# One-hots of the scatter sums built by ScalarE in two steps, row numbers copied three groups ahead

### Which function is being tuned?

```python
# value pass (layer 0): alpha is the weight of an edge and head
val_e = v_r[etype, src]
hmsg = segment_sum(alpha[..., None] * val_e, seg, num_segments=s)
...
# message pass (layer 2): the product with W is split into a node part, gathered, and an edge part
msgs = silu(concatenate([node_features[source], edge_features], -1) @ W + b)
out = segment_sum(msgs, target, num_segments=N)
...
# relation pass (layer 3)
msg = all_h[src, rel]
agg = segment_sum(msg, dst, num_segments=N)
```

### What was edited?

In the three passes the one-hot of a group leaves VectorE. ScalarE makes it in two steps: four Abs instructions (one per step of 128 edges, with the target as bias) write |target - n| to a new tile `apart`, and one Relu over the group turns it into max(0, 1 - |target - n|), which is 1 where the two agree and 0 elsewhere. ScalarE waits for its own Abs through a semaphore, and ahead of the Relu for the sums that read the one-hot's buffer before. In the value and relation passes the copies of row numbers, which stood alone on ScalarE, are now made three groups ahead, and the first three before the loop; the message pass had them three ahead already. TensorE waits for ScalarE's one-hot in place of VectorE's.

```diff
--- before.py
+++ after.py
@@ -1051,6 +1051,8 @@
 
         got = sb("got", [P, WAYS, GW, max(table_row, row)])
         hot = sb("hot", [P, WAYS, GW, P])
+        apart = sb("apart", [P, 2, GW, P])
+        s_apart, s_hot = sem("apart_s"), sem("hot_s")
         p_sum = ctx.enter_context(nc.psum_tensor(f"{name}_sum", [P, 2, GW, 512], fp32))
         s_staged, s_go, s_ready, s_summed, s_added = (sem(n) for n in ("staged", "go", "ready", "summed", "added"))
         s_zero = sem("zero")
@@ -1081,14 +1083,35 @@
                     act.wait_ge(s_got[g], turn * (16 * GW))
                 nc.scalar.activation(at[:, g, :], numbers[:, ds(kk * GW, GW)], ACT.Copy).then_inc(s_staged, 1)
 
-            grouped(act, groups, stage, ways=WAYS)
+            def one_hot(kk, way, turn):
+                for q in range(GW):
+                    ins = nc.scalar.activation(apart[:, way % 2, q, :], k.window_iota[:, 0, :], ACT.Abs,
+                                               bias=k.place[:, ds(kk * GW + q, 1)], scale=-1.0)
+                ins.then_inc(s_apart, 1)
+                act.wait_ge(s_apart, kk + 1)
+                if after(kk, WAYS):
+
+                    act.wait_ge(s_summed, (kk - (WAYS - 1)) * GW)
+                nc.scalar.activation(hot[:, way, :, :], apart[:, way % 2, :, :], ACT.Relu, bias=1.0, scale=-1.0).then_inc(s_hot, 1)
+
+            for kk in range(WAYS - 1):
+                stage(kk, kk, 0)
+
+            def both(kk, way, turn):
+                if before(kk, groups - (WAYS - 1)):
+                    stage(kk + (WAYS - 1), (way - 1) % WAYS, turn + (way > 0))
+                one_hot(kk, way, turn)
+
+            grouped(act, groups, both, last=WAYS, ways=WAYS)
 
         @block.tensor
         def _(pe):
             def sums(kk, way, turn):
                 g = way % 2
 
-                pe.wait_ge(s_ready, kk + 1)
+                pe.wait_ge(s_hot, kk + 1)
+                if weights is not None:
+                    pe.wait_ge(s_ready, kk + 1)
                 if weights is None:
                     pe.wait_ge(s_got[way], turn * (16 * GW) + 16 * GW)
                 if after(kk, 2):
@@ -1109,11 +1132,6 @@
             dve.wait_ge(s_zero, 1)
 
             def ready(kk, way, turn):
-                if after(kk, WAYS):
-
-                    dve.wait_ge(s_summed, (kk - (WAYS - 1)) * GW)
-                ins = v.tensor_tensor(hot[:, way, :, :], k.window_iota[:],
-                                      col(k.place[:, ds(kk * GW, GW)], P), ALU.is_equal)
                 if weights is not None:
 
                     dve.wait_ge(s_got[way], turn * (16 * GW) + 16 * GW)
@@ -1124,7 +1142,7 @@
                         heads_of = got[:, way, q, 0:D].rearrange("p (h d) -> p h d", d=hd)
                         factor = weights[:, ds(kk * GW + q, 1), 0:heads].squeeze(1).unsqueeze(2).to_broadcast([P, heads, hd])
                         ins = v.tensor_tensor(heads_of, heads_of, factor, ALU.mult)
-                ins.then_inc(s_ready, 1)
+                    ins.then_inc(s_ready, 1)
 
             registers = [v.alloc_register(f"{name}_window{q}") for q in range(GW)]
 
@@ -2346,6 +2364,8 @@
         attr = sb("attr", [P, WAYS, GW, DE])
         attrT = sb("attrT", [DE + 1, 2, GW, P])
         hot = sb("hot", [P, WAYS, GW, P])
+        apart = sb("apart", [P, 2, GW, P])
+        s_apart = sem("apart_s")
         p_turn = ps("turn", [P, 512])
         p_edge = ps("edge", [P, GW, D])
         p_sum = ps("sum", [P, 2, GW, D])
@@ -2417,6 +2437,16 @@
                 if before(kk, groups - 1):
                     turned(kk + 1, 1 - g)
 
+                for q in range(GW):
+                    ins = nc.scalar.activation(apart[:, g, q, :], k.window_iota[:, 0, :], ACT.Abs,
+                                               bias=k.place[:, ds(kk * GW + q, 1)], scale=-1.0)
+                ins.then_inc(s_apart, 1)
+                act.wait_ge(s_apart, kk + 1)
+                if after(kk, WAYS):
+
+                    act.wait_ge(s_summed, (kk - (WAYS - 1)) * GW)
+                nc.scalar.activation(hot[:, way, :, :], apart[:, g, :, :], ACT.Relu, bias=1.0, scale=-1.0).then_inc(s_hot, 1)
+
                 act.wait_ge(s_pre, kk + 1)
                 nc.scalar.activation(got[:, way, :, :], got[:, way, :, :], ACT.Silu).then_inc(s_message, 1)
 
@@ -2477,11 +2507,6 @@
             dve.wait_ge(s_zero, 1)
 
             def pre(kk, way, turn):
-                if after(kk, WAYS):
-
-                    dve.wait_ge(s_summed, (kk - (WAYS - 1)) * GW)
-                v.tensor_tensor(hot[:, way, :, :], k.window_iota[:],
-                                col(k.place[:, ds(kk * GW, GW)], P), ALU.is_equal).then_inc(s_hot, 1)
                 dve.wait_ge(s_edge, kk + 1)
                 dve.wait_ge(s_got[way], turn * (16 * GW) + 16 * GW)
                 v.tensor_tensor(got[:, way, :, :], got[:, way, :, :], p_edge[:], ALU.add).then_inc(s_pre, 1)
```

### Where does the old version spend its time?

How to read it: one execution, slowest core, us unless ns; L and a number is a source line. 1 busy time by engine, 2 the same in 40 slices (tenths; PEclk the granted TensorE clock), 3 DMA queues, 4 the chain that set the end, 5 groups by cost and what they waited for, 6 DMA issues and landing times. The chain is left out here.

```text
span 9640.9 us, 114445 instructions
## 1 busy us (share of the span) xinstructions
PE 6335.4 (66%) x24306; PEld 4275.1 (44%) x24307; DVE 5506.2 (57%) x10843; ACT 2241.5 (23%) x5461; POOL 5684.7 (59%) x5787
## 2 busy tenths in 40 slices
PE   1899956556045555836777677777588887855553
PEld 0455534443033333624555455554466664443332
DVE  7222235555867777465666766666666665244446
ACT  0111100000000000025555455554233333300001
POOL 0777757775037777007777457775277771177772
PEclk6999977777578888977777777777799999977886
DMA  0333355554023333135555355554344443333331
GB/s 12 107 126 123 122 164 157 156 156 128 37 75 102 103 102 97 44 78 155 151 156 151 111 161 151 155 151 116 118 126 127 127 127 117 142 102 102 102 102 57
DMA packets 627085, 1132.14 MB, mean 117 GB/s; under 512 B 256224, under 2 KB 364741, under 8 KB 607345
## 3 DMA queue, kind: packets, MB, share of 16 engines
q0 software_dynamic: 264640, 663.10, 24.7%
q1 hardware_dynamic: 348049, 456.05, 14.8%
q10 hardware_dynamic: 14112, 9.64, 0.4%
HBM read 926.77 MB, written 201.52 MB: 117 GB/s over the span
## 5 line engine op out<-in xcount | busy, mean ns | idle before, releaser
L1642 POOL DMA_INDIRECT ga_got<-h_table,src_at x1664 | 1691.1, 1016 | 1161.3 <-issue 988.7
L1098 PE MATMUL ag_sum<-ag_got,ag_hot 128*128 128x257 f32 (+1 forms) x3328 | 1182.3, 517 | 977.0 <-DVE acc L1139 483.5
L1098 PEld LDWEIGHTS ag_sum<-ag_got,ag_hot 128*128 128x128 f32 x3328 | 810.9, 255 | 1348.4 <-DVE acc L1139 722.0
L1071 POOL DMA_INDIRECT ag_got<-vr_table,ag_at x832 | 811.8, 976 | 673.5 <-ACT ag_at L1082 420.5
L1071 POOL DMA_INDIRECT ag_got<-kr_table,ag_at x832 | 813.7, 978 | 657.7 <-ACT ag_at L1082 404.6
L1779 PE MATMUL ga_ps_sum<-ga_got,ga_hot 128*128 128x264 f32 x3328 | 1129.2, 489 | 58.8 <-DVE ga_got L1854 29.7
L1139 DVE TENSOR_TENSOR acc<-acc,ag_sum 128x257 f32 (+1 forms) x1664 | 702.7, 422 | 709.9 <-PE ag_sum L1098 541.5
L2389 POOL DMA_INDIRECT ml_got<-p_table,ml_at x832 | 821.9, 988 | 478.2 <-ACT ml_at L2400 236.9
L829 POOL DMA_INDIRECT hs_key<-kr_table,hs_at x832 | 794.0, 954 | 265.4 <-issue 242.1
L847 PE MATMUL hs_ps<-acc,hs_hot 128*128 x1664 | 615.8, 535 | 450.5 <-DVE hs_hot L863 450.4
L480 POOL DMA_INDIRECT sorted_rows<-step_w x782 | 749.0, 958 | 238.8 <-issue 238.8
(11 more groups left out here) (396 smaller groups left out, 9655.8 us busy)
## 6 DMA issues: line engine op xcount, KB each, us to landing
ga_place<-place_ext SPq DMA_DIRECT2D x416, 256.0 KB
hs_place<-place_ext SPq DMA_DIRECT2D x208, 256.0 KB, 3.5
kr_table<-acc SPq DMA_DIRECT2D x49, 1024.0 KB
vr_table<-acc SPq DMA_DIRECT2D x49, 1024.0 KB
kr_table<-rp_p_out SPq DMA_DIRECT2D x49, 1024.0 KB, 3.9
ga_got<-h_table,src_at POOLq DMA_INDIRECT x1664, 2.8
ml_attr<-in_edge_attr SPq DMA_DIRECT2D x832, 32.0 KB
hs_key<-kr_table,hs_at POOLq DMA_INDIRECT x832, 3.1
```

What stands on the lines that cost most here:

```text
L1071: pool.indirect_dma_start(got[:, g, q, 0:table_row], None, table, bass.IndirectOffsetOnAxis(ap=at[:, g, q:q + 1], axis=0)).then_inc(s_got[ ...
L1098: nc.tensor.matmul(p_sum[:, g, q, 0:row], hot[:, way, q, :], got[:, way, q, 0:row], start=True, stop=True).then_inc(s_summed, 1)
L1642: pool.indirect_dma_start(got[:, slot(g) + q, :], None, k.h_table, bass.IndirectOffsetOnAxis(ap=k.src_at[:, s:s + 1], axis=0))\
```

### How long did it take before?

| what | before |
|---|---|
| time, median of 3 runs (lowest to highest) | 9633.8 us (9627.53 to 9659.93) |
| profiled execution, its own time and its span | 9642.73 us, 9640.9 us |
| busy share of the span: TensorE, VectorE, ScalarE, GpSimd | 66%, 57%, 23%, 59% |
| value pass, 2792 to 3840 us: busy TensorE, VectorE, ScalarE, GpSimd | 571.15, 754.64, 41.48, 798.61 us |
| message pass, 6930 to 8005 us: the same | 877.31, 713.06, 360.64, 810.56 us |
| relation pass, 8410 to 9465 us: the same | 600.03, 480.04, 41.66, 804.36 us |
| mean of one, VectorE: one-hot of a group (L1115, L2483), weighting of a step (L1126), addition of a step (L1139) | 687 to 689, 421, 422 ns |
| mean of one, ScalarE, message pass: Silu of a group (L2421), copy of the turned edge features (L2407), row numbers (L2400) | 1057, 590, 188 ns |

### Faster or slower?

Change in run time: -0.66%.

The changed kernel takes 9574.4 us (median of 4 runs, 9570.0 to 9576.49); the kernel before took 9632.0 us beside it. That is 57.6 us less, and the quotient of the two medians is 0.9940. The ratio worked out from all runs is 0.9934, 95% interval 0.9914 to 0.9953; it lies lower because one of the four runs before took 9659.93 us, the others 9627.53 to 9633.8.

A forecast was written before the change was run, and what follows sets the result against it. The prediction took GpSimd's gathers to pace all three passes; savings of 35 us (message), 27 us (relation) and 10 us (value) sum to 72 us off the kernel before, giving 9562 us, range 9530 to 9602.

The forecast's parts named there:

- GpSimd paces the passes and VectorE's load does not: All three touched passes: GpSimd paces them; VectorE's 0.69 us per group is not on the path by itself.
- a one-hot running at a gather's start is what lengthens it: Relation pass timeline: a gather starting while VectorE's one-hot runs takes 1.17 us, the next one 0.95 us.
- The saving in the message pass: Message pass: gathers return from a mean of 988 ns to the median 946 ns, over 832 gathers, saving 35 us.
- in the relation pass, 27 us: Relation pass: gathers return from a mean of 978 ns to the median 946 ns, over 832 gathers, saving 27 us.
- the earlier copies of row numbers are off the path: Touched passes: copying row numbers earlier does not lie on the path by itself; no saving was counted for it.
- ScalarE has room in the message pass: Message pass: ScalarE's added 2.1 us per group fits within the group's 5.0 us, and four buffers absorb lateness.
- The estimate of 4.0 us per group: Message pass: ScalarE's work with the added Abs and Relu, about 4.0 us of a group's 5.0 us.
- The feared case: Message pass: ScalarE's copy, one-hot, Silu take 5.6 us per group, costing 125 us, ending near 9690 us; slower by over 0.3%: 0.06.
- a saving of 10 us counted for the value pass: Value pass: 10 us of the gathers' 25 us excess over their median counted as saved, since the weightings stay on VectorE.

### Why was the prediction right, and where it was off?

The main cause of the gain: GpSimd's gathers pace the three passes, and VectorE's one-hot, with both inputs in SBUF, held each gather that started under it. With the one-hots on ScalarE the gathers of the message pass fell from a mean of 988 to 945 ns and those of the relation pass from 978 to 945 ns, which made the passes 36.8 and 27.5 us shorter; the value pass became 5.2 us longer; in all the kernel went from 9632.0 to 9574.4 us. With the old one-hots added to the changed kernel again, writing to a tile that nobody reads, it took 9650.2 us and the means were 991 and 986 ns; with the same instruction added in the message pass alone, and one of its inputs in PSUM, it took 9582.2 us and the mean was 945 ns.

This is what the Trainium skill's page "SBUF — State Buffer", section "Who interferes with whom", says of a VectorE instruction with two SBUF inputs against a GpSimd instruction that reads SBUF, and of one with at most one such input, outside VectorE's modes that use two ports, which does not interfere; the gather reads its row numbers from SBUF. The trace agrees on both (991 against 945 ns). The same page of the Trainium skill, section "SBUF: two separate sides", has whichever starts first keep the ports for the whole instruction. Here a one-hot that was first did hold the gather until about its own end, but a gather that was first did not hold the one-hot for its 0.95 us: the one-hot took at most 0.765 in place of 0.685 us. The measurement decides: the gather can hold and be held only near its start.

Point by point:

- That GpSimd paces the passes and VectorE's load does not: right. The median gap between gathers stayed at 0.30 us in all three passes, and with 131 us less VectorE work in its window the value pass was no shorter.
- That a one-hot running at a gather's start is what lengthens it: right, though the prediction read it from a single long gather. A count of all gathers before puts 35.2 of the message pass's 34.8 us of excess, and 27.1 of the relation pass's 26.6, on gathers that met a one-hot (the others lie a little under the median).
- The saving in the message pass, predicted as 35 us from the excess of the gathers' mean over their median, and in the relation pass, 27 us: 36.8 and 27.5 us. It was the right measure, since all of the excess came from gathers that met a one-hot.
- That the earlier copies of row numbers are off the path: right; the kernel before with these copies alone took 9639.6 us against 9637.9 without.
- That ScalarE has room in the message pass: right. The estimate of 4.0 us per group was high, in part because the four Abs overlap (1.26 us in place of 1.55): 715.5 us busy over 1020 us is 3.5 us per group of 5.0. The feared case, that ScalarE's order of work in the message pass grows longer than a group of gathers and costs 125 us, did not come.
- The term that was mis-sized: a saving of 10 us counted for the value pass, where the pass became 5.2 us longer. The step split that pass's excess of 25 us between one-hots and weightings by guess. The whole of it was the weighting's: it starts when a gather lands, so it falls on a start of a gather in each group, and it set the one-hots behind a start, where they do no harm. With the one-hots gone the weighting met the gathers a little worse (30.4 in place of 25.3 us). With the weighting left out as well, the pass fell by 30.8 us to 1038.3 us and the kernel took 9546.3 us; with the weighting left out of the kernel before, the one-hots held gathers as in the relation pass (977 ns). The difference of 15 us between the saving counted and the loss that came is about the distance between the 9562 us predicted and the 9574.4 measured.

Why the weighting met the gathers 5 us worse after the change can be read from the two traces. The gather that it meets started 849 ns (median) after the weighting's first instruction before, and 816 ns after the change, while the third instruction, the one that holds it, ends 1097 ns after the first starts in both; so the third still ran some 30 ns longer at the gather's start, and the mean excess of these gathers rose from 121 to 145 ns. Why the weighting started about 30 ns later after the group's last gather (2934 in place of 2902 ns) stays open.

### What carries over to other kernels?

Where GpSimd's gathers pace a stage, compare the mean of their duration with the median, and look in the timeline at what VectorE runs at the start of each long one; VectorE's instructions with two inputs in SBUF cost there, while those with an operand from PSUM, and ScalarE's, did not. What such an instruction costs depends on its phase, the place of its start between the starts of two gathers, and not on its busy time alone. One that is released by a gather's landing meets every group at much the same place; in the value pass the costs of two such instructions did not add up, and removing one gained nothing. Moving work off an engine that does not pace the stage paid here only through this interference.

### What did the runs show of the hardware that was not expected?

- The hold is as long as the VectorE instruction still runs after the gather's start, less 0.13 us, up to some 0.5 us for a one-hot of 0.69 us, and zero for one that began after the gather or less than some 40 ns ahead of it; in the three passes no gather over 970 ns was without such an instruction. Of four weightings of 0.42 us in a row, 1.43 us in all, one alone held the gather, by 254 ns at most before the change and 239 ns after it.
- Taking one of the two inputs of the same 685 ns instruction from PSUM in place of SBUF took the whole interference away: 205 of the message pass's gathers met it and the longest of 832 was 962 ns, against 1466 ns with both inputs in SBUF in the same pass.
- Four Abs instructions of ScalarE of 128 x 128, each 388 ns in the records, took 1.26 us in a row in place of 1.55 us: they overlap.
